# Second cross attention of a two-layer decoder kernel: values as weights, probabilities streamed, two heads on the two column halves

### What is the reference?

```python
xn = layer_norm(x, ln_g, ln_b)
cn = layer_norm(context, cln_g, cln_b)
q = (xn @ Wq).reshape(b, n, HEADS, DIM_HEAD).transpose(0, 2, 1, 3) * scale
k, v = jnp.split(cn @ Wkv, 2, axis=-1)                 # 375 x 64 each, shared by all heads
sim = jnp.einsum('bhid,bjd->bhij', q, k) + mask[:, None, :, :]
attn = jax.nn.softmax(sim, axis=-1)
out = jnp.einsum('bhij,bjd->bhid', attn, v)
out = out.transpose(0, 2, 1, 3).reshape(b, n, INNER) @ Wout
val, gate = jnp.split(xn @ W1, 2, axis=-1)
out = out + jax.nn.silu(gate) * val @ W2
```

### What was edited?

The values become the weights (125 x 64) and the turned probabilities are streamed (112 columns), for two heads at a time: the even head writes PSUM partitions 0 to 63, the odd one 64 to 127, and their products alternate. The result has features on partitions already, so the back transposes fall away. The reciprocals of the row sums are spread over 64 partitions by products with the identity (8 for each 8 heads, again on the two halves), ScalarE copies these from PSUM, and VectorE multiplies the result by them into oT. The mixing of two heads is issued at each odd head, and the output product of the first four tiles is no longer split around the last back transposes.

```diff
+        rb = sb("rb", [P, 2, 4, T])
 ScalarE
-                def e_keep(n):
-                    act.wait_ge(s("e_o_turned"), n + 1)
-                    A(oT[:, 4 * n:4 * n + 4, :], ps[7][:, 0:4 * T].rearrange("p (a b) -> p a b", b=T), ACT.Copy).then_inc(s("e_oT"), 1)
+                def e_keep_sums(n):
+                    act.wait_ge(s("e_spread"), n + 1)
+                    A(rb[:, n], ps[7][:, 0:4 * T].rearrange("p (a b) -> p a b", b=T), ACT.Copy).then_inc(s("e_rb"), 1)
...
                     if h == 11:
-                        e_keep(0)
-                e_keep(1)
+                        e_keep_sums(0)
+                e_keep_sums(1)
 VectorE
-                def e_norm(n):
+                def e_sums(n):
+                    dve.wait_ge(s("e_exp"), 8 * n + 8)
+                    V.reciprocal(rs[:, 8 * n:8 * n + 8], rs[:, 8 * n:8 * n + 8]).then_inc(s("e_recip"), 1)
+
+                def e_keep_o(n):
                     dve.wait_ge(s("e_mixed"), n + 1)
-                    c.link(V.reciprocal(rs[:, 8 * n:8 * n + 8], rs[:, 8 * n:8 * n + 8]))
-                    V.tensor_tensor(qsq[:, 512 * n:512 * n + 512].rearrange("p (h d) -> p h d", d=DH), ps[5 + n][0:T, :].rearrange("p (h d) -> p h d", d=DH),
-                                    rs[:, 8 * n:8 * n + 8].unsqueeze(2).to_broadcast([T, 8, DH]), ALU.mult).then_inc(s("e_norm"), 1)
+                    dve.wait_ge(s("e_rb"), n + 1)
+                    V.tensor_tensor(oT[:, 4 * n:4 * n + 4, :], ps[5 + n][:, 0:4 * T].rearrange("p (a b) -> p a b", b=T), rb[:, n], ALU.mult).then_inc(s("e_oT"), 1)
...
                     if h == 9:
-                        e_norm(0)
-                e_norm(1)
+                        e_sums(0)
+                    if h == 13:
+                        e_keep_o(0)
+                e_sums(1)
+                e_keep_o(1)
 TensorE
-                def e_mix(h):
-                    pe.wait_ge(s(("e_pT_a", "e_pT_d")[h % 2]), h // 2 + 1)
+                def e_mix(hp):
+                    for half, kept in enumerate(("e_pT_a", "e_pT_d")):
+                        pe.wait_ge(s(kept), hp + 1)
                     for m in range(CH):
-                        ins = mm(ps[5 + h // 8][0:T, (h % 8) * DH:(h % 8 + 1) * DH], p1T[:, h % 4, m, :], v1[:, m, :], m == 0, m == CH - 1)
-                    if h % 8 == 7:
+                        for half in range(2):
+                            ins = mm(ps[5 + hp // 4][half * DH:(half + 1) * DH, (hp % 4) * T:(hp % 4 + 1) * T],
+                                     v1[:, m, :], p1T[:, (2 * hp + half) % 4, m, :], m == 0, m == CH - 1)
+                    if hp % 4 == 3:
                         ins.then_inc(s("e_mixed"), 1)
-                def e_back(n):
-                    pe.wait_ge(s("e_norm"), n + 1)
+                def e_spread(n):
+                    pe.wait_ge(s("e_recip"), n + 1)
                     if n:
-                        pe.wait_ge(s("e_oT"), n)
-                    for m in range(4):
-                        ins = nc.tensor.transpose(ps[7][:, m * T:(m + 1) * T], qsq[:, tile(4 * n + m)], ident[0:T, 0:T])
-                    ins.then_inc(s("e_o_turned"), 1)
+                        pe.wait_ge(s("e_rb"), n)
+                    for j in range(8):
+                        h, half = 8 * n + j, j % 2
+                        ins = mm(ps[7][half * DH:(half + 1) * DH, (j // 2) * T:(j // 2 + 1) * T], rs[:, h:h + 1].to_broadcast([T, DH]), ident[0:T, 0:T], True, True)
+                    ins.then_inc(s("e_spread"), 1)
...
                     e_turn(h)
-                    if h:
-                        e_mix(h - 1)
+                    if h % 2 and h > 1:
+                        e_mix(h // 2 - 1)
                     if h == 11:
-                        e_back(0)
-                e_mix(H - 1)
+                        e_spread(0)
+                e_spread(1)
+                e_mix(HP - 1)
                 pe.wait_ge(s("e_oT"), 1)
-                by_tokens(ps[2][0:T, 0:D], oT, "wo1", False, True, range(3))
-                e_back(1)
-                by_tokens(ps[2][0:T, 0:D], oT, "wo1", False, True, range(3, 4))
+                by_tokens(ps[2][0:T, 0:D], oT, "wo1", False, True, range(4))
                 add_x(2, X, False)
                 pe.wait_ge(s("e_oT"), 2)
                 by_tokens(ps[2][0:T, 0:D], oT, "wo1", False, True, range(4, 8)).then_inc(s("e_y"), 1)
```

### Where does the old version spend its time?

The page is one execution under the profiler, slowest core; times in us unless marked ns, Lnnn a source line. Parts: engine busy times, 40 slices in busy tenths (PEclk is TensorE's granted clock), DMA queues, the critical chain, the costliest instruction groups (busy, mean ns, idle before and its releaser), DMA issues.

```text
span 236.4 us, 3613 instructions; the slowest of 8 cores (233.4 to 236.4 us)
## 1 busy us (share of the span) xinstructions
PE 218.4 (92%) x1449; PEld 194.0 (82%) x1449; DVE 100.2 (42%) x257; ACT 90.4 (38%) x217; POOL 18.2 (8%) x22
## 2 busy tenths in 40 slices
PE   7269999896999998999989999999989999999994
PEld 7169577784599988999869899999879789999883
DVE  2045999768241314785645252557343100000000
ACT  3021879333332355100340265676347233323230
POOL 6000016127000000000050000000000000000000
PEclk9858999998899999999999799999999999999999
DMA  6999998508020466345983047800043297889300
GB/s 115 256 401 287 312 360 297 204 7 265 1 90 3 180 227 216 133 177 177 291 281 144 0 172 211 328 1 3 0 164 97 97 340 226 298 295 308 137 0 19
DMA packets 7281, 42.09 MB, mean 178 GB/s; under 512 B 925, under 2 KB 1525, under 8 KB 2914
## 3 DMA queue, kind: packets, MB, share of 16 engines
q1 hardware_dynamic: 7266, 41.88, 52.6%
HBM read 41.76 MB, written 0.11 MB: 177 GB/s over the span
## 4 chain that ended last, share of the span: by engine, by line
PE 77%; DVE 12%; DMA 5%; POOL 2%; ACT 2%; issue 1%; SPq 1%; DVEq 0%
PE bank L171 67%; DMA ring<-w_qk 5%; DVE kz L507 2%; PE bank L1035 2%; DVE xn L454 2%; PE bank L780 2%; POOL prob L227 2%; PE bank L752 1%; DVE prob L519 1%; DVE cT L500 1%; DVE split_lo L477 1%; PE bank L173 1%; PE bank L174 1%; PE bank L175 1%; DVE mx L518 1%
## 5 line engine op out<-in xcount | busy, mean ns | idle before, releaser
L171 PE MATMUL bank<-xT,ring 128*128 128x112 f32 x592 | 71.7, 281 | 7.1 <-DMA ring<-w_qk 6.6
L171 PEld LDWEIGHTS bank<-xT,ring 128*128 128x128 f32 x592 | 70.6, 198 | 8.8 <-DMA ring<-w_qk 6.1
L171 PE MATMUL bank<-ring,hT 128*112 128x256 f32 x196 | 44.5, 379 | 0.0
L171 PEld LDWEIGHTS bank<-ring,hT 128*112 128x112 f32 x196 | 33.7, 177 | 6.6
L433 ACT ACTIVATE hT<-bank,cb_sb 128x112 f32<-128x112 f32 x64 | 17.2, 361 | 30.1 <-PE bank L171 30.0
L737 DVE SCALAR_TENSOR_TENSOR X<-bank,share,X 112x256 f32<-112x256 f32 x8 | 3.9, 484 | 49.6 <-PE bank L171 49.6
L780 PE MATMUL bank<-ident 128*128 128x128 f32 x92 | 15.1, 329 | 1.6 <-POOL ident L218 1.6
L780 PEld LDWEIGHTS bank<-ident 128*128 128x128 f32 x92 | 14.3, 239 | 1.8 <-POOL ident L218 1.6
L688 DVE CUSTOM_DVE_ANT_0 p<-bank,mask_sb 112x375 f32<-112x375 f32 x16 | 8.7, 548 | 8.7 <-PE bank L171 8.6
L171 PE MATMUL bank<-v,p1T 125*112 125x64 f32 x96 | 11.7, 258 | 0.0
L173 PE MATMUL bank<-split_hi,cTs_hi 128*125 128x512 f32 x24 | 11.1, 463 | 0.6 <-DVE split_lo L477 0.6
(11 more groups left out here) (189 smaller groups left out, 281.2 us busy)
## 6 DMA issues: line engine op xcount, KB each, us to landing
ring<-w_e SPq DMA_DIRECT2D x16, 1024.0 KB, 6.3
ring<-w_gu SPq DMA_DIRECT2D x4, 1024.0 KB, 6.4
ring<-w_f SPq DMA_DIRECT2D x3, 1024.0 KB, 6.1
ring<-w_wq SPq DMA_DIRECT2D x2, 1024.0 KB, 10.7
ring<-w_w SPq DMA_DIRECT2D x2, 1024.0 KB, 13.0
ring<-w_dn SPq DMA_DIRECT2D x4, 512.0 KB, 4.7
ring<-w_qk SPq DMA_DIRECT2D x2, 512.0 KB, 8.4
ring<-w_qk SPq DMA_DIRECT2D x1, 1024.0 KB, 13.4
```

The lines of the kernel that those rows point to most:

```text
L171: return nc.tensor.matmul(o, left, right, start=start, stop=stop)
```

### What were the times without the change?

| what | us |
|---|---|
| median of 3 runs (lowest to highest) | 239.72 (238.85 to 240.01) |
| span of the profiled execution, slowest core | 236.4 |
| PE busy in the span | 218.4 (92%) |
| DVE busy | 100.2 (42%) |
| ACT busy | 90.4 (38%) |
| loop over 16 heads with its output product | about 148.8 to 173.0 |

### Faster or slower?

New time over old: 0.9941, so faster.

| | before | after |
|---|---|---|
| median of 20 runs each (us) | 239.83 | 238.44 |
| span of the profiled execution, slowest core (us) | 236.4 | 236.5 |
| spans of all cores (us) | 233.4 to 236.4 | 232.4 to 236.5 |
| mean granted clock of the cores | 0.962 to 0.985 | 0.947 to 0.976 |

The changed kernel takes 0.9941 of the time before, with a 95% interval of 0.9929 to 0.9953, about 1.4 us less. The two profiled spans do not show it, because the clock was lower in the second; the stage has to be read where both were at full clock.

A forecast was written before the change was run, and what follows sets the result against it. The prediction took TensorE to bound the stage. Mixing -3.2, spreading +1.1, the filled gap -0.4, and waits with width changes +0.7 gave -1.8 us, so 237.9 us, with a range of 236.8 to 243.0 us.

The forecast's parts named there:

- The stage is bound by TensorE: Whole stage: TensorE is busy 19.95 of 20 us at full clock, against ScalarE 12.9 and VectorE 12.0.
- A pair costs 0.70 us if the halves overlap: Mixing of two heads: 6 x 0.117 = 0.70 us instead of 1.10, so eight pairs save 3.2 us.
- Its price of 0.117 us an instruction: Mixing instruction streaming 112 columns: 0.117 us, taken from the expert stage's 5.4 us / 46.
- The spreading costs 1.1 us more than the back transposes: Spreading row sums: 16 instructions, 0.94 us, replace four back transposes, 0.39 us, twice, costing 1.1 us more.
- 0.4 us come back in the gap behind the last copy: End of stage: mixing two heads and the second spreading fill TensorE's 0.52 us behind VectorE's last copy, returning about 0.4.
- 0.7 us are lost to waits and changes of width: Loop: ScalarE's copy of spread sums delaying the next exponential, plus full-to-half width changes in each pair, cost 0.7 us.
- The sum: Whole kernel: -3.2 + 1.1 - 0.4 + 0.7 = -1.8 us, so 237.9 us.
- If the halves don't overlap, the kernel ends near 244.6 us: Rival: float32 halves run one after the other, ending near 244.6 us; slower by over 0.5% had chance 0.30.
- its price for the mixing: Rival's mixing term: 96 x 0.117 = 11.2 us, 2.4 us more than before.
- Its other term, 2.9 us for a spreading without overlap: Rival's spreading term: the two spreadings take 3.7 us, 2.9 us more.

### Why was the prediction right in its direction and size, and where it missed?

**Main cause.** The change makes the kernel 1.4 us faster (0.9941, interval 0.9929 to 0.9953) because products on the two column halves of TensorE run at the same time, also in float32. Two heads of mixing take 0.73 us instead of 1.10 us on an engine that is busy without a gap: the trace has one instruction on each half starting together every 0.096 us, where before a single one started every 0.098 us. With the very same count of instructions, weights and streams on one column half only, a pair took 1.29 us and the kernel 1.5% longer than before (interval 1.0024 to 1.0283); with the halves in turn instead of alternating the time was 1.000 of before. About half of what the mixing gives is handed back: to the dearer division by the row sums and to new waits for the exponential.

**The stage is bound by TensorE.** This held. TensorE was busy for 10.80 of 10.80 us in the changed loop, and every change to its work showed in the time.

**A pair costs 0.70 us if the halves overlap.** It measured 0.72 to 0.73 us where the pair stands alone. The prediction could not show the overlap from the profile and took it as given, and that its size fits is in part luck. Its price of 0.117 us an instruction came from products with 128 columns of weights; here two start together every 0.096 us, and the rest lies at the edges of the block. From the last turn to the first mixing instruction it is 0.20 us by the start times, and from the last mixing instruction to the scores 0.19 us, where the kernel before had 0.11 and 0.07 us. The Trainium skill, "TensorE: Matmul & The Clock Gate", Part 3, says that matmuls placed on different tiles of the array, by rows or by columns, run at the same time; the runs here agree, with 0.73 against 1.29 us. "TensorEngine Tiling (Array Packing)", section Performance Considerations, of the Trainium skill names this same exchange of weights and stream, with two column tiles, for a streamed size of 64 or less; here it paid 0.37 us a pair of heads. In the running loop only 0.29 us of it arrived, as two heads went from 2.51 to 2.22 us.

**The spreading costs 1.1 us more than the back transposes.** By the chain one spreading is about 0.8 us against 0.39, so the two cost about 0.8 us more. The forecast had 1.1 us. With the reciprocals, the spreading, the copy and the multiplication left out altogether, the kernel took 2.0 us less.

**0.4 us come back in the gap behind the last copy.** This step missed. It took the 0.52 us of VectorE's last copy in the chain of waits for idle time of TensorE. Before, one head of mixing already filled most of that gap and TensorE idled for only 0.2 us. In the changed kernel it idles 0.2 us again, now for the reciprocals, which VectorE finishes behind that same copy. Nothing came back.

**0.7 us are lost to waits and changes of width.** The forecast gave no row for this figure. The waits are 0.7 to 0.8 us in two places, but only one of them is the one foreseen. One is behind ScalarE's copy of the spread sums. The other is at head 2: with the mixing moved to odd heads, TensorE reaches a turn before its exponential. The paired schedule put alone on the kernel before had waits at the same two heads, the second behind ScalarE's copy of the back-turned result, and took 1.003 of its time. Moving the copy of the spread sums one turn later did not remove the wait; it moved to the next head. What a change of width costs was not tried by itself; the longer distances at the edges of each pair, about 0.1 us more at either edge, are what the trace shows of it.

**The sum.** At full clock the stage, from the first turn to the layer norm behind it, went from 24.4 to 23.0 us. By the terms: mixing -3.0 (8 x 0.37), spreading +0.8, waits +0.8, which is -1.4 us; by the 0.29 us a pair of the running loop the mixing would be -2.3. The kernel before with the paired schedule alone lies between the two and narrows this down: its stage took 24.8 us, so schedule and waits cost 0.4 us, and the rest of the change gave 1.8 us. With 0.8 us of that spent on the spreading, the mixing gave 2.6 us, 0.32 us a pair, between the two readings. The forecast of -1.8 us was 0.4 too much in all: 0.4 for the gap that gave nothing back and 0.6 for the mixing, against 0.3 each that the spreading and the waits came out cheaper. That the total came this near is in part such cancelling.

**If the halves don't overlap, the kernel ends near 244.6 us.** This rival did not come true, but most of its price for the mixing stands. It gave the mixing 2.4 us more than before, at 0.117 us an instruction. With both heads of each pair on one half, and the spreading still on two, an instruction cost 0.107 us (1.29 / 12) where a pair stands alone; by the pieces of the chain that is 1.5 us more for eight pairs than before, and 2.2 us more in the running loop (1.82 - 0.34 = 1.48 us a pair against 1.20). The whole stage took 27.4 us, 3.0 us more than before. Its other term, 2.9 us for a spreading without overlap, was not tried: with both in turn the halves still overlap where they meet, an instruction cost 0.08 us, and the kernel took the time of before.

**The clock.** The profile after has a granted clock of 0.81, between TensorE's levels of 1.2 and 2.4 GHz, on all cores from about 144 us on, for 5 to 15 us, and it has such stretches from about 25 us on too. The profile before has none, so this hid the gain in that pair of profiles. On core 0:

```profile
144.00:148.00 4.00, 4.00 (x19) 3.32 (x18) 0.41 (x2) 2.31 (x5) 0.00 (x0) 0.82 0.75 262
148.00:152.00 4.00, 4.00 (x32) 3.38 (x30) 2.69 (x10) 3.37 (x10) 0.00 (x0) 0.81 0.76 266
152.00:156.00 4.00, 4.00 (x37) 3.57 (x37) 2.66 (x10) 2.64 (x8) 0.00 (x0) 0.81 0.00 0
160.00:164.00 4.00, 3.96 (x46) 3.28 (x44) 2.44 (x9) 2.76 (x8) 0.00 (x0) 1.00 0.02 4
```

It isn't the narrow products that bring it: it began before the first of them, it also came at 25 us, where both kernels run the same code, the kernel of before with only its schedule changed had 0.81 at the same place, and in a second profile of the changed kernel two cores stayed at 1.00 throughout the loop. Whether the change alters the mean clock a little stays open (0.965 against 0.970 on four cores). The Trainium skill, "TensorE: Matmul & The Clock Gate", Part 1, describes a limiter that takes a whole die to 13/16 once three of its cores run dense matmuls, and holds it while the load lasts. The value of 0.81 agrees with the traces; its end in the middle of an unchanged loop and the two cores of a die that stayed at 1.00 do not.

### What carries over to other kernels?

Where weights of a product are wide (112 columns) and the stream is short (64), exchange them and put two independent products on the two column halves, alternating instruction by instruction; in blocks one after the other the same work gained nothing, and the exchange with all of the mixing on one half made the stage 3.0 us longer, its spreading and waits included. Price what must follow from the new layout: here the row sums had to be brought from partitions to columns, and together with its waits that cost about 2 us. When work is taken out of a full engine's loop, look at which producer it reaches earlier; two waits for an exponential that had been hidden took 0.7 to 0.8 us.

### What did the runs show of the hardware that was not expected?

- Float32 products, each two instructions, overlap on the two column halves in full inside a block: one on each half starts every 0.096 us, and on one half alone one every 0.096 us. With the edges, 12 instructions took 0.73 us, 0.06 us each, against 0.107 us on one half.
- 64 streamed columns against 112 columns of weights started every 0.098 us in the kernel before, no faster than 112 streamed against 64.
- In blocks, one half after the other, 12 instructions took 0.97 us, less than the 1.29 us on one half, although the halves met at only one border a pair: the first three of the second block started among the last three of the first.
- Run times lie over the longest core span by about 2.0 us in all five sets of runs of kernels with 3671 instructions, and by 1.8 us in those with 3613 or 3600. The page of the larger ones counts one more transfer of instructions (12 against 11). That this is the cause was not tried.
